# A written-out instruction order from the layers' step 16 on, and image 3's patches moved to TensorE's third step

## The diff under test

Three things are changed; no operation is added or dropped, and the operands stay the same except for the bank of image 3's patches.

1. The loops over steps end at step 15 (`LEAVES` is 16). What steps 16 to 19 did is written out, one call after the other, in a new order for each engine, and more of the joint stage now stands in the first block: there TensorE goes on to the first half of image 0's joint MLP and to image 1's `sum_over_tokens`.
2. The second block's loop over steps is replaced on all engines by a written-out order too. Experts of image 0 now start between the joint pieces of images 2 and 3.
3. Image 3's patches go to bank 7 instead of bank 3, their matmuls move on TensorE from the end of step 1 to step 2, behind `turn_maxima(0)`, and the addition of positions moves on VectorE to step 2. The first item's second group of scores for the maximum waits for two images instead of four.

```diff
-    square_bank, x_bank, small_bank, patch_bank = C.bank[0:2], C.bank[4], C.bank[5], (C.bank[7], C.bank[3])
+    square_bank, x_bank, small_bank, patch_bank = C.bank[0:2], C.bank[4], C.bank[5], [C.bank[b] for b in (7, 3, 7, 7)]
...
         if c == 0 and n >= 2:
-            pe.wait_ge(added, n - 1)
+            pe.wait_ge(added, 1 if n == 2 else 3)
...
                 if i == 0 and u == 1:
-                    pe.wait_ge(M.added, NB)
+                    pe.wait_ge(M.added, 2)
...
         @block.tensor                                   (layers)
-            for s in range(STEPS):
+            for s in range(LEAVES):
...
-                joint(s, LEAVES + 3, J.with_values, 0)
-                joint(s, LEAVES + 3, J.key_value_sums, 0)
-                joint(s, LEAVES + 2, J.gram_products, 0)
                 if s < 2:
                     M.embed(s + 1, 0)
+                if s == 2:
+                    M.embed(3, 0)
+                    M.embed(3, 1)
                 stage(s, turn_first)
...
-                if s == 1:
-                    M.embed(3, 0)
-                    M.embed(3, 1)
...
+            scores(15, 4)
+            scores(15, 5)
+            J.gram_products(0)
+            scores(15, 6)
+            scores(15, 7)
+            turn_second(14)
+            values(15, 0, 0)
+            values(15, 0, 1)
+            mlp_up(14)
+            values(15, 1, 0)
+            values(15, 1, 1)
+            J.sum_over_tokens(0)
+            mlp_down(14)
+            J.with_values(0)
+            project_out(15)
+            J.key_value_sums(0)
+            J.turn_rows(1)
+            turn_second(15)
+            J.gram_products(1)
+            mlp_up(15)
+            J.query_output(0)
+            J.attend(0)
+            J.turn_attention(0)
+            mlp_down(15)
+            J.sum_over_tokens(1)
+            J.mlp_up(0, 0)
+            J.mlp_up(0, 1)
...
         @block.scalar                                   (layers)
+            J.copy_m(0)
+            J.scale_output(0)
+            J.turned_rows(1)
+            second_scaled(15)
+            J.copy_w(0)
+            hidden(15)
+            J.turned_attention(0)
+            J.copy_m(1)
...
         @block.vector                                   (layers)
                 stage(s, first_norm)
-                joint(s, LEAVES + 1, copy_turned_weights)
+                if s == 2:
+                    M.add_position(3)
...
         @block.tensor                                   (tail)
-            for s in STEPS:
-                stage(s - 4, turn_shares)
-                stage(s - 5, first_layer, 2, 1)
-                stage(s - 2, J.query_output)
...
+            J.with_values(1)
+            J.mlp_up(0, 2)
+            J.mlp_up(0, 3)
+            J.key_value_sums(1)
+            J.mlp_down(0)
+            J.query_output(1)
+            J.turn_rows(2)
+            J.attend(1)
+            J.gram_products(2)
+            J.turn_attention(1)
+            turn_expert_rows(0)
...
+            J.sum_over_tokens(2)
+            expert_biases(0)
+            J.with_values(2)
+            J.key_value_sums(2)
+            first_layer(0, 0, 0)
+            J.turn_rows(3)
+            first_layer(0, 0, 1)
...
```

More of the change, by code:

```diff
@@ L830, in _ @@
                 stage(s - 1, maximum, 6)
-                joint(s, LEAVES + 1, copy_weight_products)
-                joint(s, LEAVES + 1, J.joint_norm, 0)
-                joint(s, LEAVES + 2, J.joint_norm, 1)
+            maximum(14, 7)
+            mlp_residual(12)
+            leave_layers(0)
+            J.final_norm(0)
+            softmax_divided(13)
+            attention_residual(13)
+            maximum(15, 0)
+            maximum(15, 1)
+            second_norm(13)
+            values_with_bias(15)
+            for u in range(2, 6):
+                maximum(15, u)
+            maximum(15, 6)
+            maximum(15, 7)
+            mlp_residual(13)
+            J.joint_statistics(0)
+            copy_turned_weights()
+            leave_layers(1)
+            softmax_divided(14)
+            J.joint_norm(0)
+            J.final_norm(1)
+            copy_weight_products()
+            attention_residual(14)
+            second_norm(14)
+            J.square_norms(0)
+            J.joint_statistics(1)
+            J.over_key_norms(0)
+            J.joint_norm(1)
+            softmax_divided(15)
+            mlp_residual(14)
+            J.key_products(0)
+            attention_residual(15)
+            leave_layers(2)
+            second_norm(15)
+            J.final_norm(2)
+            J.square_norms(1)
+            J.over_query_norms(0)
+            J.over_key_norms(1)
+            J.joint_statistics(2)
+            mlp_residual(15)
         @block.scalar
@@ L935, in _ @@
                 stage(s - 2, one_over_denominators)
+            for u in range(0, 4):
+                exponential(14, u)
+            exponential(14, 4)
+            exponential(14, 5)
+            second_scaled(13)
+            hidden(13)
+            exponential(14, 6)
+            exponential(14, 7)
+            guard(15)
+            one_over_denominators(14)
+            for u in range(0, 4):
+                exponential(15, u)
+            J.turned_rows(0)
+            exponential(15, 4)
+            exponential(15, 5)
+            exponential(15, 6)
+            exponential(15, 7)
+            second_scaled(14)
+            hidden(14)
+            one_over_denominators(15)
+            J.copy_m(0)
[6 more added lines that the diff above has]
+            J.copy_m(1)
         @block.tensor
@@ L1152, in _ @@
                 stage(s - 2, values, 0, 1)
+            scores_for_max(14, 7)
+            scores(13, 7)
+            mlp_down(12)
+            turn_maxima(14)
+            values(13, 1, 0)
+            values(13, 1, 1)
+            project_out(13)
+            scores(14, 0)
+            scores(14, 1)
+            scores_for_max(15, 0)
+            scores_for_max(15, 1)
+            scores(14, 2)
+            scores(14, 3)
+            project_values(15)
+            scores(14, 4)
+            scores_for_max(15, 2)
+            scores(14, 5)
+            values(14, 0, 0)
+            turn_second(13)
+            scores_for_max(15, 3)
+            scores(14, 6)
+            scores(14, 7)
+            scores_for_max(15, 4)
+            mlp_up(13)
+            scores_for_max(15, 5)
+            scores_for_max(15, 6)
+            values(14, 0, 1)
+            scores_for_max(15, 7)
+            mlp_down(13)
+            turn_joint_weights()
+            turn_maxima(15)
+            values(14, 1, 0)
+            values(14, 1, 1)
+            joint_weight_products()
+            scores(15, 0)
+            scores(15, 1)
+            project_out(14)
+            scores(15, 2)
+            scores(15, 3)
+            turn_first_image()
+            scores(15, 4)
[25 more added lines that the diff above has]
+            J.mlp_up(0, 1)
     return ph
@@ L1590, in expert_rstd @@
                 J.rstd_of(n, 2, NC, n + 1, sm["eps3"], sm["rstd3"])
[L1592 to L1600, removed]
+            J.add_attention(0)
+            J.final_rstd(3)
+            J.final_affine(3)
+            J.add_last_bias(1)
+            expert_rstd(0)
+            J.add_attention(1)
+            J.one_over_key_norms(2)
+            J.joint_rstd(3)
+            expert_rstd(1)
+            J.add_last_bias(2)
+            J.one_over_query_norms(2)
+            J.add_attention(2)
+            J.one_over_key_norms(3)
+            J.add_last_bias(3)
+            expert_rstd(2)
+            J.one_over_query_norms(3)
+            J.add_attention(3)
+            expert_rstd(3)
         @block.vector
@@ new lines, in _ @@
+            J.key_products(1)
+            J.final_statistics(3)
+            J.final_norm(3)
+            J.joint_norm(2)
+            J.joint_statistics(3)
+            J.joint_residual(0)
+            expert_statistics(0)
+            J.over_query_norms(1)
+            expert_norm(0)
+            J.square_norms(2)
+            top_two(0)
+            shares(0)
+            J.over_key_norms(2)
+            J.joint_residual(1)
+            expert_statistics(1)
+            J.key_products(2)
+            J.joint_norm(3)
@@ new lines, in _ @@
+            low_rows(0)
+            expert_norm(1)
+            J.over_query_norms(2)
+            scale_hidden(0, 0, 0)
+            scale_hidden(0, 0, 1)
+            scale_hidden(0, 1, 0)
+            scale_hidden(0, 1, 1)
+            J.square_norms(3)
+            top_two(1)
+            J.over_key_norms(3)
+            scale_hidden(0, 2, 0)
+            scale_hidden(0, 2, 1)
+            low_hidden(0, 0)
+            scale_hidden(0, 3, 0)
+            low_hidden(0, 1)
+            scale_hidden(0, 3, 1)
@@ new lines, in _ @@
+            J.key_products(3)
+            J.joint_residual(2)
+            low_hidden(0, 2)
+            scale_hidden(0, 4, 0)
+            scale_hidden(0, 4, 1)
+            shares(1)
+            low_rows(1)
```

(271 more changed lines are left out.)

193 lines of the change are left out of this document (75 added, 118 removed).

## The program it belongs to

```python
def tok(x):                                   # per image: 196 patches of 16x16x3 -> 128, plus a class token
    h = concat([cls, patches(x) @ conv_w + conv_b]) + pos_embed          # 197 x 128
    for i in range(4):
        q, k, v = split_heads(layernorm(h) @ qkv_w[i] + qkv_b[i])        # 8 heads of 16
        h = h + softmax(q @ k.T * scale) @ v @ proj_w[i] + proj_b[i]
        h = h + gelu(layernorm(h) @ fc1_w[i] + fc1_b[i]) @ fc2_w[i] + fc2_b[i]
    return layernorm(h)

h = concat([tok(x), tree_encoding(x_txt)])    # 197 + 77 = 274 rows of 128 per image

def joint(x):                                 # x = layernorm(h)
    q, k, v = l2norm(x @ wq), l2norm(x @ wk), x @ wv
    attn = (q * sum(k * v, tokens)) @ wo + x
    return relu(attn @ w1 + b1) @ w2 + b2 + attn
h = h + joint(layernorm(h))

def experts(x):                               # top 2 of 8 experts, all eight computed
    w = shares_of_top_two(x @ gate_w + gate_b)
    return sum_e(w_e * (relu(x @ w1[e] + b1[e]) @ w2[e] + b2[e]))
h = h + experts(layernorm(h))
```

## Baseline

| | us |
|---|---|
| median of 3 runs | 402.45 (400.4 to 404.11) |
| profiled execution, its own time | 405.7 |
| span of its slowest core (core 5) | 403.9 |
| spans of the eight cores | 394.9 to 403.9 |
| TensorE (PE) busy | 335.8 (83%) |
| VectorE (DVE) busy | 266.0 (66%) |
| ScalarE (ACT) busy | 207.7 (51%) |
| GpSimd (POOL) busy | 113.2 (28%) |

### Its profile

One profiled execution on the slowest core, in us unless ns is written; L12 is line 12 of the kernel. 1 busy time (PEld: TensorE's weight loads), 2 busy tenths in 40 slices (PEclk: granted clock), 3 DMA queues, 4 the chain that ended last, 5 costly groups with the idle time before them and its releaser, 6 DMA issues. The chain is left out here.

```text
span 403.9 us, 8514 instructions; the slowest of 8 cores (394.9 to 403.9 us)
## 1 busy us (share of the span) xinstructions
PE 335.8 (83%) x3007; PEld 280.4 (69%) x3007; DVE 266.0 (66%) x937; ACT 207.7 (51%) x429; POOL 113.2 (28%) x215
## 2 busy tenths in 40 slices
PE   0499958988998889888889878936688999998995
PEld 0498945766776767766668666724466879987994
DVE  7334357466777567767677766452238679999994
ACT  1135213577887578877778755614141353534341
POOL 5300021323545244453322332336234122010000
PEclk9999978699999899999999989885699899999999
DMA  3983532243233323212221110000000033030400
GB/s 63 135 140 69 142 100 58 87 125 91 77 104 94 95 66 80 84 42 50 63 63 47 48 32 3 2 0 1 0 2 0 3 111 114 2 112 2 140 16 14
DMA packets 32419, 25.00 MB, mean 62 GB/s; under 512 B 7146, under 2 KB 31059, under 8 KB 31865
## 3 DMA queue, kind: packets, MB, share of 16 engines
q1 hardware_dynamic: 31222, 23.78, 23.1%
q10 hardware_dynamic: 1155, 0.68, 0.7%
HBM read 14.01 MB, written 0.60 MB: 36 GB/s over the span
## 5 line engine op out<-in xcount | busy, mean ns | idle before, releaser
L670 DVE TENSOR_REDUCE att_negm<-bank 99x2 f32<-99x394 f32 x128 | 69.7, 565 | 22.9 <-PE bank L965 20.8
L845 ACT ACTIVATE att_E<-bank 99x396 f32<-99x396 f32 (+1 forms) x128 | 59.2, 504 | 21.8 <-PE bank L950 21.2
L950 PE MATMUL bank<-qst,kst 114*99 114x198 f32 (+1 forms) x256 | 51.8, 301 | 1.2 <-ACT att_E L845 0.8
L965 PE MATMUL bank<-kst,qst 112*99 112x198 f32 x256 | 49.6, 287 | 1.3 <-DVE att_negm L670 0.8
L950 PEld LDWEIGHTS bank<-qst,kst 114*99 114x99 f32 (+1 forms) x256 | 35.7, 181 | 11.7 <-issue 5.0
L965 PEld LDWEIGHTS bank<-kst,qst 112*99 112x99 f32 x256 | 35.0, 173 | 7.6 <-issue 4.1
L582 POOL TENSOR_TENSOR att_ve<-att_mv,eps 99x2 f32<-99x2 f32 x16 | 3.1, 195 | 97.7 <-DVE att_mv L684 97.7
L356 PE MATMUL bank<-emb_w,emb_img 112*98 112x128 f32 x128 | 25.1, 368 | 5.6 <-ACT emb_img L197 5.6
L985 PE MATMUL bank<-att_E,vblk 98*32 98x198 f32 (+1 forms) x512 | 28.8, 343 | 0.9 <-ACT att_E L845 0.9
L985 PE MATMUL bank<-att_E,oblk 98*32 98x198 f32 (+1 forms) x512 | 28.4, 340 | 0.0
L356 PEld LDWEIGHTS bank<-emb_w,emb_img 112*98 112x98 f32 x128 | 23.9, 270 | 5.7 <-issue 5.7
(11 more groups left out here) (220 smaller groups left out, 842.7 us busy)
## 6 DMA issues: line engine op xcount, KB each, us to landing
qst<-att_parts SPq DMA_DIRECT2D x96, 49.5 KB, 2.3
kst<-att_parts SPq DMA_DIRECT2D x96, 49.5 KB, 2.3
tail_spread<-weights_dram SPq DMA_DIRECT2D x4, 1096.0 KB, 5.9
emb_img<-in_x_dram SPq DMA_DIRECT2D x12, 196.0 KB, 10.8
tail_ew<-in_L_ffn_w_dram SPq DMA_DIRECT2D x16, 128.0 KB, 2.4
layers_fc<-in_L_tok_fc_w_dram SPq DMA_DIRECT2D x1, 512.0 KB
layers_fc<-in_L_tok_fc_w_dram SPq DMA_DIRECT2D x2, 256.0 KB
tail_w<-in_L_attn_w_dram SPq DMA_DIRECT2D x2, 256.0 KB
```

The source lines that it names most:

```text
L670: dve.tensor_reduce(negm[p][:, c_, g::PAIRS], src, AX.X, ALU.max, negate=True).then_inc(maxed, 1)
L845: act.activation(E[c_][0:nk, g, :, :], score_bank[u % 2][0:nk, 0:2 * NTP].rearrange("p (j t) -> p j t", j=2), ACT.Exp, scale=HD ** -0.5).t ...
L950: mm = pe.matmul(score_bank[u % 2][0:nk, j * NTP:(j + 1) * NTP], kst[q4][j][0:GUARD + 2, g, c_ * CP:c_ * CP + nk], qst[q4][0:GUARD + 2, g, :],
L965: mm = pe.matmul(max_bank[u % 2][0:CP, j * NTP:(j + 1) * NTP], qst[q4][0:GUARD, g, c_ * CP:(c_ + 1) * CP], kst[q4][j][0:GUARD, g, :], star ...
```

## Timing with the edit

Change in run time: -5.9%.

| | before | changed |
|---|---|---|
| device time, median, us | 402.36 (400.40 to 404.11) | 379.02 (376.85 to 379.73) |
| ratio, 95% interval | | 0.941 (0.935 to 0.947) |
| profiled execution, its own time, us | 405.7 | 378.6 |
| spans of the eight cores, us | 394.9 to 403.9 | 367.6 to 376.8 |

The changed kernel is 23.3 us faster. The page of the changed kernel's slowest core (core 6): the span, and the busy time of the engines with their share of the span and their instructions.

A forecast was written before the change was run, and what follows sets the result against it. TensorE was taken to set the pace of layers and experts, with waits while the layer pipeline drains. Terms of 12.5, 1.5 and 2.5 us summed to 16.5 us, giving 386 us, range 376 to 397.

The forecast's parts named there:

- The main cause: Layer drain: TensorE waits for single steps of one image's chain; joint pieces of images 0 and 1 fill these waits.
- The drain's term: End of the first block: joint work about 15 us further on, some 2.5 us paid again at the meeting, 12.5 remain.
- The second block's term: Joint stage: experts of image 0 that start earlier fill further waits, 1.5 us, VectorE being at 18.86 of 20 us.
- The first steps: Start: image 3's patch matmuls, put behind the maxima, fill TensorE's 2.91 us wait for normalised rows; 2.5 us taken.
- The clock: Layer drain: TensorE's granted clock 0.74 and 0.67; a dense order could give back some 18 of 30 us.
- The other side: Fixed order makes one engine wait for another out of turn; eight more waits of 3 us, 410 us; 0.04 slower.

## Afterwards

### Why the prediction was right in its direction and cause, and missed the size of two terms

The change made the kernel 23.3 us faster (402.36 to 379.02 us), at a ratio of 0.941 (0.935 to 0.947). The forecast was 386 us, 16.5 us faster: 12.5 us from the drain, 1.5 us from the second block and 2.5 us from the first steps. The drain begins where TensorE turns (transposes) the last item's maxima; lengths of stretches are medians of the eight cores.

**The main cause.** While the layers drain, TensorE waited on the chain of one item at a time; now pieces of images 0 and 1 of the joint stage stand in these waits, and image 0's joint MLP begins 26.6 us behind the start of the drain instead of 50.6. With those pieces moved behind the layers' last ones, and every other order kept new, it began at 49.0 us and the kernel took 401.1 us; with the whole drain in its old order and the second block new it began at 50.6 us and the kernel took 402.9 us, no faster than before (1.000, 0.997 to 1.003). From the start of the drain to the end the median core went from 156.1 to 135.1 us, and on the slowest cores TensorE's idle time there from 26.7 to 14.0 us. The forecast had named this cause.

**The drain's term, 12.5 us: too small.** The forecast had the first block end with image 0's joint MLP 15 us earlier, and took off 2.5 us for the meeting of the blocks that now comes after it. The joint MLP came 24.0 us earlier (50.6 to 26.6), and TensorE waited at the meeting only 1.00 us instead of 2.46. Of the 24.0 us 7.0 lie ahead of the last item's `mlp_down` (32.0 to 25.0 us) and 17.0 behind it, where the kernel before still had the meeting and the rest of image 0's chain, with image 1's rows, ahead of that MLP (18.6 us, now 1.6). The row near 300 us that the forecast took is the second half of that MLP; the changed first block ends with the first half, which in the kernel before stands 2 us ahead, so that on like pieces the forecast was nearer to 13 us than to 15:

```profile
297.74 1.09 PE L1469 MATMUL bank<-joint_zT,tail_w 128*128 128x274 f32 x4
```

One measured figure comes close to 12.5 us, and that is luck: with the second block in its old loops the stretch from the start of the drain to the end fell by 12.2 us (156.1 to 143.9). This is the same 24.0 us, less 11.8 us that the old loops then lose behind the joint MLP (117.3 us to the end, 105.5 before).

**The second block's term, 1.5 us: too small, and its reason failed.** Behind the new drain the new order there was worth 8.8 us in the stretch of the median core (143.9 us with the old loops, 135.1 with the new), and in time 5.0 us by the medians (384.0 and 379.0 us) or 4.0 us by the ratios (0.951 and 0.941). It did this by keeping the drain's gain, not by adding to it: from image 0's joint MLP to the end the kernel before took 105.5 us and the changed kernel 108.4, so that 21.0 of the 24.0 us arrive at the end. The forecast argued that experts which start earlier can't fill much, VectorE being busy 18.86 of 20 us. That row is from 340 us on, when the experts were already running. The experts that start earlier fill the stretch ahead of it: there, from the last layer's end to the first expert matmul, VectorE was busy 25.25 of 46.16 us and TensorE's clock was 0.88. The first expert matmul moved from 79.9 to 51.5 us behind the start of the drain; with the old loops it came at 68.4 us. Some 4 us of the 8.8 came behind the last joint MLP (52.0 to 48.0 us), where fewer expert matmuls were left (317 of TensorE's instructions on the slowest core instead of 338). Part of the rest is a misfit that only the old loops have, one wait of 4.60 us for VectorE's products of image 1, so 8.8 us is not all merit of the new order.

**The two orders need each other.** On the old drain, with the joint pieces that were missing at its head, the second block's new order made the stretch 4.5 us longer (160.6 us), on the new drain 8.8 us shorter. The forecast's two terms came to 14.0 us and the stretch gave 21.0; a sum of independent terms could not show how they hang together.

**The first steps, 2.5 us: held.** Image 3's patch matmuls were to fill a wait of 2.91 us. With their move undone the kernel took 382.3 us, so it is worth 3.3 us by the medians and 2.3 us by the ratios (0.947 and 0.941); the stretch from the first to the fourth turned rows of the layers went from 39.9 to 36.8 us, and the layers behind it passed the gain on (172.8 and 173.5 us).

**The clock.** The forecast counted waits and clock together as 18 us to be had in 30 us of the drain, of which some 4.7 us (16.26 less 11.6) were matmuls at a low clock. TensorE's busy time from the drain on did fall, from 130.3 to 122.1 us. But it is not a gain of 8 us beside the waits: matmuls that nobody reads, put into the waits of the kernel before, raised the granted clock from 0.78 and 0.88 to 0.90 and 0.96, and that stretch fell by 2.0 us (156.1 to 154.1), with no gain in the whole time that can be told. Under "Terms", the Trainium skill's page "TensorE: Matmul & The Clock Gate" puts the penalty at about the throttled time times the share of pulses withheld; an estimate by that rule would have these added matmuls give back some 8 us (0.22 of 35.2 us and 0.12 of 46.2 us before, 0.10 of 34.4 us and 0.04 of 44.1 us with them), and the measured 2.0 us decide. The added matmuls outlasted some waits (the last `mlp_down` of the layers came at 32.8 us instead of 32.0), so 2.0 us is a lower bound; how much of the difference this explains stays open. Put into the kernel that has the joint pieces behind the layers, such matmuls gave 7.8 us of its 24.7 us back (159.8 to 152.0); on five of the cores the clock was then 1.00 and 0.96, and the stretch still took 150.2 to 152.2 us beside 135.1, so that most of what the filled waits won there is not clock.

**The other side, slower by a piece out of turn: did not happen.** The forecast gave 410 us if one engine's fixed order made a wait for another. ScalarE's copy for image 0 does stand ahead of the last item's hidden rows, but the last item's `mlp_down` came at 25.0 us behind the start of the drain instead of 32.0. A price of 2.5 us is there: with the joint pieces moved behind the layers it came at 22.5 us.

### What to carry to other kernels

When a pipeline drains, look for independent work of the next stage that can stand in its waits, and move that work to every engine's program at once; to put the same work behind the drain, in the same order, lost nearly everything here (401.1 against 379.0 us). Then order what follows anew too: with the next block's old loops half of the 24.0 us was lost again. Judge what a filler can win by the rows of the stretch that it will fill, not by those of the stretch where it stood. Busy time that falls because the granted clock rose is not by itself time won: put matmuls that nobody reads into the waits, and see what the stretch gains.

### What the runs showed of the hardware

The granted clock followed TensorE's activity whether or not the results were used: with seven added matmuls in waits of the drain the mean granted clock up to the last item's `mlp_down` was 0.90 instead of 0.78, and with two more at the block's end it was 0.96 instead of 0.88 up to the first expert matmul. The Trainium skill's "TensorE: Matmul & The Clock Gate", Part 1, says that the throttled state is the default and that activity releases it; these windows agree. The last item's eight `mlp_down` matmuls took 2.03 us at a granted clock of 0.50 (1.2 GHz) in the kernel with the joint pieces behind the layers, 1.12 us at 1.00 (2.4 GHz) when matmuls that nobody reads were put into its waits, and 1.06 us at 1.00 in the changed kernel. Not expected was how little of that came through to the end of the kernel before: the clock rose by a tenth over 80 us, and the stretch from the start of the drain to the end fell by 2.0 us.
